# Attention prepared by groups of four heads, scores of two heads at a time in fp32r row tiles

## The diff under test

Queries and keys are prepared by groups of four heads: their columns in the projection are ordered by group, the first group is rotated and normalised before the score loop together with the second, the third and fourth inside the loop. The first attention's input LayerNorm of the LayerNorm becomes one LayerNorm with a corrected variance; its gain goes into the weights, its offset and the projection's bias into one row, added by one more product. A group's rows are transposed in float32 (8 transposes), split into a high and a low fp32r part, and placed by 24 DMAs as three parts of 16 rows for each head and side, two heads in one tile at partitions 0 and 64. The negated maxima come by DMA too, as two parts, for each half of the tokens. Two heads' products go to two banks of one pair, taken in turn from three pairs; one reduction takes two heads' maxima, and the mask is added in two 64-row halves. The exponentials' steps follow the maxima of their half by two steps; the products for them are formed as those for the maxima below.

```diff
-BATCH = 2
-PARTS = 6 * HD
-SHIFT = 3
+ROW = HD * 2 * GH
+PARTS = 3 * HD
+SHIFT = 2
+STRIPE = 64
+LAG = 2
...
-        stacked_xt = sb("stacked_xt", [P, 2 * GH * T], BF16)
+        stacked_xt = sb("stacked_xt", [P, GH * T], F32R)
...
+            dve.tensor_scalar(vareps[:, mine], meanvar[:, mine, 1], 1.0 + EPS, EPS * EPS, ALU.mult, ALU.add).then_inc(s["var"], 1)
+            link(dve, "dve", dve.tensor_scalar(xnorm[:, mine], meanvar[:, mine, 1], EPS, None, ALU.add))
+            link(dve, "dve", dve.reciprocal(xnorm[:, mine], xnorm[:, mine]))
+            link(dve, "dve", dve.tensor_tensor(xnorm[:, mine], xnorm[:, mine], meanvar[:, mine, 1], ALU.mult))
+            dve.tensor_scalar(xnorm[:, mine], xnorm[:, mine], D * HD ** -0.5, None, ALU.mult).then_inc(s["squares"], 1)
+
...
+                for c in range(KC):
+                    for gb, cols in gained_columns:
+                        act.activation(cols(w_qkv[0], c), cols(qkv_raw, c), ACT.Copy, scale=in_gb[:, gb, c:c + 1]).then_inc(s["w_hi"], 1)
+                act.activation(w_out[0], wo_raw, ACT.Copy).then_inc(s["w_hi"], 1)
...
+        exp_at, exp_step = {}, []
+        for unit in range(GROUPS * NU):
+            g, i = unit // NU, unit % NU
+            t = max(exp_step[-1] + 1 if unit else 0, g * NU + (FIRST if i < FIRST else NU) + LAG)
+            exp_at[t] = unit
+            exp_step.append(t)
+        STEPS = exp_step[-1] + 1
+
...
+        turn_at = {}
+        for g in range(GROUPS):
+            turn_at[g * NU + FIRST] = ("neg", g, 0)
+            turn_at[g * NU + NU] = ("neg", g, 1)
+            if g:
+                for n in range(NHALF):
+                    turn_at[(g - 1) * NU + (2 * n + 1 if g == 1 else 3 * n + 3)] = ("stack", g, n)
+        for g in range(GROUPS):
+            for n in range(NHALF):
+                t = exp_step[g * NU + (FIRST if n == 0 else NU) - 1] + 4
+                assert t not in turn_at
+                turn_at[t] = ("o", g, n)
...
+            place_ones(sp, s, 0)
+            place_ones(sp, s, 1)
+            for n in range(NHALF):
+                place(sp, s, 0, n, slice(n * HALF, (n + 1) * HALF))
+            for g in range(GROUPS):
+                shift(sp, s, g, 0)
+                if g + 1 < GROUPS:
+                    if g + 1 == 2:
+                        sp.wait_ge(*s.after("v_proj", TB // 2))
+                        place_ones(sp, s, 2)
+                    if g + 1 == 3:
+                        sp.wait_ge(*s.after("e_scores", 2 * NU))
+                    place(sp, s, g + 1, 1, slice(0, T))
+                shift(sp, s, g, 1)
+
+        def place_ones(sp, s, i):
+
+            for slot in range(2):
+                row = STRIPE * slot + PARTS
+                sp.dma_start(stacked[i][row:row + SHIFT, 1, :, :].rearrange("p i (r c) -> p (i r) c", c=P).bitcast(F32),
+                             bcast(ones[0:SHIFT, :].bitcast(F32), 1, 2 * T // P)).then_inc(s["ones_in"], 16)
+
+        def place(sp, s, g, n, cols):
+
+            sp.wait_ge(*s.after("stack_hi", 2 * g + n + 1))
+            sp.wait_ge(*s.after("stack_lo", 2 * g + n + 1))
+            for pair in range(2):
+                for slot in range(2):
+                    for side, parts in enumerate(((turned_hi, turned_hi, turned_lo), (turned_lo, turned_hi, turned_hi))):
+                        row = GH * HD * side + HD * (2 * pair + slot)
+                        for i, part in enumerate(parts):
+                            to = STRIPE * slot + HD * i
+                            sp.dma_start(stacked[g % 3][to:to + HD, side, pair, cols].bitcast(F32), part[row:row + HD, cols].bitcast(F32))\
+                              .then_inc(s[f"second_in{pair}" if n > g else f"stack_in{pair}"], 16)
+
+        def shift(sp, s, g, n):
+
+            sp.wait_ge(*s.after("neg_copied", 2 * g + n + 1))
+            for j in range(GH):
+                row = STRIPE * (j % 2) + PARTS
+                sp.dma_start(stacked[g % 3][row:row + SHIFT, 0, j // 2, n * HALF:(n + 1) * HALF].bitcast(F32),
+                             neg_rows[SHIFT * j:SHIFT * (j + 1), :].bitcast(F32)).then_inc(s["shift_in"], 16)
+
...
+        def sines(pool, s, kind, g, n):
+
+            pool.wait_ge(*s.after("table", NHALF if kind == "attn0" else 1))
+            pool.wait_ge(*s.after("taken", 4 * (n + 1)))
+            if g:
+                pool.wait_ge(*s.after("rotated", 2 * (g - 1) + n + 1))
+            first, second = twins(kind, of_group(qk_tok, g, n))
+            to_first, to_second = twins(kind, by_sin[n])
+            by_first, by_second = table_twins(kind, sine, n)
+            pool.tensor_tensor(to_first, second, by_first, ALU.mult)
+            pool.tensor_tensor(to_second, first, by_second, ALU.mult).then_inc(s["sines"], 1)
+
...
+        def take_act(act, s, b):
+
+            act.wait_ge(*s.after("proj", b + 1))
+            act.activation(qk_tok[:, b, :], banks[b][:], ACT.Copy).then_inc(s["taken"], 1)
+
...
+        def stack_act(act, s, g, n):
+
+            act.wait_ge(*s.after("stack_turned", 2 * g + n + 1))
+            if g:
+                for pair in range(2):
+                    act.wait_ge(*s.after(f"stack_in{pair}", landed(g - 1)))
+                    if g == 1:
+                        act.wait_ge(*s.after(f"second_in{pair}", landed(0)))
+            act.activation(turned_hi[:, n * HALF:(n + 1) * HALF], stack_bank(g, n)[:], ACT.Copy).then_inc(s["stack_hi"], 1)
+
...
+        def cosines(dve, s, kind, g, n):
+
+            dve.wait_ge(*s.after("table", NHALF if kind == "attn0" else 1))
+            dve.wait_ge(*s.after("taken", 4 * (n + 1)))
+            dve.tensor_tensor(by_head(by_cos[n]), by_head(of_group(qk_tok, g, n)),
+                              bcast(cosine[:, 4 * n:4 * n + 4, :], 2, 2 * GH), ALU.mult).then_inc(s["cosines"], 1)
+
+        def rotate(dve, s, g, n):
+
+            dve.wait_ge(*s.after("cosines", 2 * g + n + 1))
+            dve.wait_ge(*s.after("sines", 2 * g + n + 1))
+            dve.tensor_tensor(of_group(qk_tok, g, n), by_cos[n], by_sin[n], ALU.add).then_inc(s["rotated"], 1)
+
...
+        def variance(dve, s, g, n):
+
+            dve.wait_ge(*s.after("squared", 2 * g + n + 1))
+            link(dve, "dve", dve.reduce_sum(head_stat[n][:].rearrange("p (b h) -> p b h", b=4), by_head(by_cos[n]), axis=AX_X))
...
+        def scale_heads(dve, s, g, n):
+
...
+            heads = by_head(of_group(qk_tok, g, n))
+            dve.tensor_tensor(heads, heads, bcast(head_stat[n][:].rearrange("p (b h) -> p b h", b=4), 3, HD), ALU.mult)\
+               .then_inc(s["scaled"], 1)
+
...
+        def stack_dve(dve, s, g, n):
+
+            dve.wait_ge(*s.after("stack_hi", 2 * g + n + 1))
+            q = slice(n * HALF, (n + 1) * HALF)
+            dve.tensor_tensor(turned_lo[:, q], stack_bank(g, n)[:], turned_hi[:, q].bitcast(F32), ALU.subtract).then_inc(s["stack_lo"], 1)
+
...
+            for n in range(NHALF):
+                cosines(dve, s, kind, 0, n)
+                rotate(dve, s, 0, n)
                 if kind == "attn0":
+                    sum_heads(dve, s, 0, n)
+                    centre(dve, s, 0, n)
+            if kind == "attn0":
+                for n in range(NHALF):
+                    variance(dve, s, 0, n)
+                    scale_heads(dve, s, 0, n)
+                    gain_first(dve, s, n)
+            for n in range(NHALF):
+                stack_dve(dve, s, 0, n)
+            for n in range(NHALF):
+                cosines(dve, s, kind, 1, n)
+            for n in range(NHALF):
+                rotate(dve, s, 1, n)
+            if kind == "attn0":
+                for step in (sum_heads, centre, variance, scale_heads):
+                    for n in range(NHALF):
+                        step(dve, s, 1, n)
+            dve.wait_ge(*s.after("taken", TB))
...
+                if g < GROUPS:
+                    b, c, k0, w = MAX_UNITS[u]
+                    for pair in range(2):
+                        job = 2 * t + pair
+                        dve.wait_ge(*s.after("scores", job + 1))
+                        dve.reduce_max(row_max[:, b, GH * g + 2 * pair:GH * g + 2 * pair + 2, c], rings[ring_of["max", job]][:, :, 0:w],
+                                       axis=AX_X).then_inc(s["maxed"], 1)
+                    if u == FIRST - 1:
+                        negate(dve, s, g, 0)
+                    if u == NU - 1:
+                        negate(dve, s, g, 1)
+                    ahead = g + 2
+                    if ahead < GROUPS:
+                        if u == 3:
+                            for n in range(NHALF):
+                                cosines(dve, s, kind, ahead, n)
+                        if u == 4:
+                            for n in range(NHALF):
+                                rotate(dve, s, ahead, n)
+                        if kind == "attn0" and u == 5:
+                            for n in range(NHALF):
+                                sum_heads(dve, s, ahead, n)
```

(108 more changed lines are left out.)

896 lines of the change are left out of this document (402 added, 494 removed).

## The computation

```python
x = x + 0.5 * ffn(layernorm(x), W1, W2, W3)      # silu gate, Walsh-Hadamard transform, down projection
x = x + attention_0(layernorm(x), ...)           # 16 heads of 16, causal, over 1024 tokens
x = x + 0.5 * ffn(layernorm(x), W1, W2, W3)
x = x + 0.5 * experts(layernorm(x), ...)         # 16 experts, top 4
x = x + attention_1(layernorm(x), ...)           # 16 heads of 16, causal, over 1024 tokens
x = x + 0.5 * experts(layernorm(x), ...)

def attention_0(x, ...):
    q = layernorm(x, qn_g, qn_b) @ Wq + bq
    k, v = split(layernorm(x, kvn_g, kvn_b) @ Wkv + bkv)
    q, k = rotary(q, x), rotary(k, x)            # rotation scaled by the norm of the token's x
    q, k = layernorm(q, ln_g, ln_b), layernorm(k, ln_g, ln_b)    # per head
    w = softmax(causal(q @ k.T / 4))
    return (w @ v) @ Wo + bo

def attention_1(x, ...):                         # q, k, v of one projection with bias
    q, k = rotary(q), rotary(k)
    return softmax(causal(q @ k.T / 4)) @ v
```

## Baseline

| what | value |
|---|---|
| time, median of 3 runs (lowest to highest) | 1313.19 us (1312.94 to 1317.55) |
| the profiled execution: its span | 1314.6 us |
| busy share of the span: PE, DVE, ACT, POOL | 85%, 67%, 40%, 33% |
| TensorE, the first feed-forward part's last product ends; first score product of the first attention | 104 us; 196 us |
| TensorE, first product of the next stage after the first attention | 384.5 us |
| TensorE, the experts' last transposes; first transpose of the second attention's queries and keys | 764 us; 813 us |
| TensorE, last of these transposes; first product of the next stage after the second attention | 823 us; 1006.6 us |
| 290 to 330 us (inside the first score loop): busy PE, DVE, ACT, POOL | 35.1, 28.5, 22.6, 5.6 us of 40 |
| 90 to 200 us (preparation, first attention): busy PE, DVE, ACT, POOL | 47.1, 86.0, 27.6, 44.1 us of 110 |

### Its profile

One profiled execution on the slowest core, in us unless ns is written; L12 is line 12 of the kernel. 1 busy time (PEld: TensorE's weight loads), 2 busy tenths in 40 slices (PEclk: granted clock), 3 DMA queues, 4 the chain that ended last, 5 costly groups with the idle time before them and its releaser, 6 DMA issues. The chain is left out here.

```text
span 1314.6 us, 17328 instructions
## 1 busy us (share of the span) xinstructions
PE 1112.0 (85%) x6088; PEld 779.4 (59%) x6088; DVE 879.6 (67%) x1585; ACT 529.9 (40%) x818; POOL 440.2 (33%) x434
## 2 busy tenths in 40 slices
PE   4995327998899979999999955799888899999997
PEld 3784224443357848777777844344433587777775
DVE  5466789677443447777777769966743577777775
ACT  3333125665643333333333321566565333333332
POOL 2024343330000105555554434432001355555452
PEclk9998658999899989999999977898989799999999
DMA  3100000000010012112222200000000221122210
GB/s 137 51 1 1 0 1 1 2 1 1 1 37 13 0 59 71 70 65 76 80 80 80 54 0 0 1 1 18 32 1 0 98 64 67 70 80 80 80 56 32
DMA packets 19867, 51.38 MB, mean 39 GB/s; under 512 B 6320, under 2 KB 10304, under 8 KB 19808
## 3 DMA queue, kind: packets, MB, share of 16 engines
q1 hardware_dynamic: 18784, 50.29, 11.4%
q10 hardware_dynamic: 1024, 0.30, 0.1%
HBM read 49.41 MB, written 1.18 MB: 38 GB/s over the span
## 5 line engine op out<-in xcount | busy, mean ns | idle before, releaser
L815 POOL TENSOR_TENSOR arena<-arena 128x512 f32<-128x512 f32 x128 | 165.3, 1292 | 305.5 <-DVE arena L799 262.1
L756 DVE TENSOR_TENSOR hid_lo<-arena,hid_hi 128x512 fp32r<-128x512 f32 x128 | 148.4, 1159 | 144.1 <-ACT hid_hi L772 143.0
L1200 DVE TENSOR_REDUCE row_max<-all_banks 128x1 f32<-128x512 f32 (+3 forms) x384 | 191.2, 550 | 73.2 <-PE all_banks L1351 46.0
L772 ACT ACTIVATE hid_hi<-arena 128x512 fp32r<-128x512 f32 x128 | 81.2, 634 | 311.0 <-POOL arena L815 308.7
L392 PE MATMUL all_banks<-xt_hi,wr_hi 128*128 128x512 f32 x512 | 201.3, 393 | 2.0 <-DVE xt_lo L327 2.0
L392 PE MATMUL all_banks<-xt_lo,wr_hi 128*128 128x512 f32 x512 | 200.3, 391 | 0.0
L392 PE MATMUL all_banks<-xt_hi,wr_lo 128*128 128x512 f32 x512 | 200.2, 391 | 0.0
L1039 ACT ACTIVATE arena<-all_banks 128x1024 f32<-128x1024 f32 (+1 forms) x192 | 153.6, 813 | 100.3 <-PE all_banks L1366 77.7
L392 PE MATMUL all_banks<-hid_hi,wr_hi 128*128 128x512 f32 x256 | 103.4, 404 | 20.2 <-DVE hid_lo L756 20.2
L392 PEld LDWEIGHTS all_banks<-xt_hi,wr_hi 128*128 128x128 f32 x512 | 96.9, 189 | 25.5 <-issue 3.0
L392 PEld LDWEIGHTS all_banks<-xt_lo,wr_hi 128*128 128x128 f32 x512 | 97.0, 189 | 20.2
(11 more groups left out here) (207 smaller groups left out, 1938.7 us busy)
## 6 DMA issues: line engine op xcount, KB each, us to landing
arena<-in_moe_w SPq DMA_DIRECT2D x32, 770.0 KB, 5.7
arena<-score_rows SPq DMA_DIRECT2D x32, 512.0 KB, 4.2
arena<-in_attn_wqkv SPq DMA_DIRECT2D x2, 768.0 KB, 5.1
x<-in_x SPq DMA_DIRECT2D x1, 1024.0 KB, 6.2
arena<-in_w1t SPq DMA_DIRECT2D x1, 1024.0 KB, 8.7
arena<-in_w3t SPq DMA_DIRECT2D x1, 1024.0 KB, 11.2
arena<-in_w2t SPq DMA_DIRECT2D x1, 1024.0 KB, 14.4
out<-x SPq DMA_DIRECT2D x1, 1024.0 KB, 4.5
```

Of the source, the lines that this page charges most:

```text
L756: dve.tensor_tensor(hid[u % 2][1][:], m_scaled[u % 2], hid[u % 2][0][:].bitcast(F32), ALU.subtract)\
L772: act.activation(hid[u % 2][0][:], m_scaled[u % 2], ACT.Copy).then_inc(s["hid_hi"], 1)
L815: pool.tensor_tensor(m_scaled[u % 2], m_hid[u % 2], score_wide[par][:, n * HALF:(n + 1) * HALF], ALU.mult)\
L1200: dve.reduce_max(row_max[:, b, GH * g + j, c:c + 1], banks[max_bank(job)[0]][:, 0:w], axis=AX_X)\
```

## On the chip

| | before | after |
|---|---|---|
| time, median of 4 runs each (lowest to highest) | 1314.76 us (1312.94 to 1317.55) | 1332.36 us (1331.04 to 1335.20) |
| the profiled execution: span, mean granted TensorE clock | 1314.6 us, 0.93 | 1329.2 us, 0.88 |

A forecast was written before the change was run, and what follows sets the result against it. The prediction took VectorE to bound the score loops after the change, and subtracted 61 us of preparation and 63 us of loops from 1313 us: about 1190 us, range 1145 to 1250.

The forecast's parts named there:

- The preparation: Both attentions before the first score product: 52 us in the first, 38 instead of 59 in the second; 40 + 21 us saved.
- The score loops: Loops of both attentions, about 188 and 180 us before: 30 and 33 us taken off.
- The split: Preparation saving by attention: 40 us in the first, 21 us in the second.
- the strongest way to a slower kernel: Placement by 24 small DMAs a group, 48 for the first: at 2 us each 96 us, ending near 1340 us.
- the sum of the likeliest case: Whole kernel, preparation and loop savings taken off: 1313 - 61 - 63, about 1190 us.
- VectorE then bounds the loop: Score loops: with paired products and 64 bfloat16 transposes per group become 8, VectorE replaces TensorE (busy 35 of 40 us) as limit.
- The first half: Score loops on TensorE: two heads' products in separate 64-row tiles should run side by side; no separate time given.
- 15 us of reductions saved in each attention: Score loops on VectorE: reducing two heads together saves 96 x 152 ns = 15 us per attention.
- 18 us of preparation in the first: First attention's score loop: preparing later groups costs some 18 us of VectorE time, set against the savings.
- The reduction's saving: VectorE's maxima in the loops: 152 ns fixed cost per reduction, saved by reducing two heads together.
- times of the loop at the old clock: Score loops: starting times of about 188 and 180 us, TensorE busy 35 of 40 us; no term for the clock.

## Looking back

### Why the prediction was wrong

The forecast was 1190 us (1145 to 1250), with a chance of 0.08 for slower; the kernel took 1332.36 us against 1314.76. The preparation came out as forecast. The score loops, put at 63 us shorter, became 73 us longer. Four things are told below; one of them, the count of DMA issues, was separated by an experiment and accounts for 38 of the 142 us between forecast and result, and alone for more than the 17.6 us of slowing.

- **Preparation: right.** The forecast took 61 us off by preparing one group of four heads ahead of the scores in place of all sixteen. Measured from the last transposes to the first score product, the first attention went from 91.9 to 45.9 us and the second from 58.8 to 44.2: 60.6 us, with the placement's first wait included. The split was off (46 and 15 for 40 and 21), the sum was not. But this stretch ends at the first score product, which needs only the first pair's 12 of the 48 placements: the waits for the other 36 fall into the loops.

- **The main cause of the slower time: 48 single DMA issues ahead of each first group.** SyncE issues one placement every 0.63 us, so 48 of them take 30 us; the first two waits of TensorE for them are 8.45 and 6.87 us. The second group's copy may overwrite the source tile only when the last of them has read it; that wait idles ScalarE for 22.3 us, VectorE behind it for 13.25 and TensorE for 12.3. With the first group alone placed by 8 DMAs of 48 rows for each half in place of 24 of 16 rows, the same bytes, the kernel took 1294.4 us, 0.985 of the kernel before (0.981 to 0.989). The 32 issues saved in each of the two attentions are together worth 38 us; these rows are not the right ones, so this is the time of such a change and not the change itself.

- **The step that failed there: a price taken from the landing, and no price in the sum.** The prediction named these small DMAs as the strongest way to a slower kernel, at 2 us each from the spacing of landings in the prologue, 96 us for the first placement and an end near 1340 us. The price was three times too high: the measured spacing is 0.63 us. The time came near to that figure by luck, because other terms failed too. And it was left to the chance of 0.08 for a slower kernel: the sum of the likeliest case had no price for the chain that 30 us of issues start inside the loop. The rows that it read give each load's time from its own issue, and not the distance of landings; the distance of issues stood in the same trace, 0.5 us in its first rows on ScalarE's queue and at most 0.7 behind them:

```profile
0.75 0.44 ACTq L167 DMA_DIRECT2D ident<-in_ident  x1
...
1.22 0.45 ACTq L168 DMA_DIRECT2D arena<-in_hadamard  x1
...
1.70 0.45 ACTq L169 DMA_DIRECT2D arena<-in_mask_qk  x1
```

  The Trainium skill ("DMA: Bandwidth & Descriptors", section "Issuing engines are not separate DMA queues") says of the time that the sequencer takes to initiate a DMA that it "is usually small relative to the DMA itself". For one DMA this case shows 0.63 us against landings of 2.0 to 2.4 us; but the landings overlapped and the issues did not, so 48 issues took 30 us, more than any landing.

- **"VectorE then bounds the loop": wrong, TensorE still does.** The forecast held that two heads' products in separate 64-row tiles run side by side, which would leave VectorE as the limit, and took 63 us off the loops; the terms that it priced for this, 15 us of reductions saved in each attention against 18 us of preparation in the first, do not add up to that. The first half held: in the third group 24 products of 484 ns each took 5.9 us of busy time. But a pair of 512 columns held TensorE for 0.50 us, where two in a row had held it for 0.60. In that group, at nearly equal clocks (0.96 before, 1.00 after), TensorE's busy time went from 38.47 to 32.87 us and VectorE's from 29.98 to 26.86; the group from 41.7 to 38.3 us. TensorE fell by 15% and stayed in front. With maxima over 128 columns only, VectorE's work in equal steps halved (13.3 to 6.4 us) and the steps gave 1.6 of 18.7 us; with TensorE filled as well, VectorE at 14.5 in place of 27.2 us changed a group from 42.57 to 42.52 us. The reduction's saving itself was read rightly, 147 ns on a pair of 512 columns; it lay off the path there. (The run with the short maxima alone took 1319.1 us as a whole, 13 less, of which 9.3 in the two first groups, where VectorE also prepares the next.) The Trainium skill ("TensorEngine Tiling (Array Packing)", section "Theoretical Speedup") gives up to 2x for a side of at most 64. The trace shows less, with the format changed as well, from 96 rows of bfloat16 to 48 and 50 of fp32r: the busy time of the score products in a third group went from 28.3 us (13.9, 0.8 and 13.6 by line) to 21.1 us (10.3, 0.3, 8.7 and 1.8), and the weighing, untouched, stayed at 10 us.

- **A clock that the forecast left out.** It took times of the loop at the old clock, 0.92. After the change TensorE was busy 5.9 of the 24 us from 148 to 172 us at a granted clock of 0.50, and over the first loop the clock averaged 0.76, with 1.00 being the full 2.4 GHz; so TensorE was busy 166.2 us for less work, against 164.4 before. Equal third groups took 38.3 us at 1.00 in the first attention and 47.0 us at 0.68 in the second. With the weighing cut to 128 columns the clock stayed at 0.50 from 140 to 360 us and the kernel took 1336.78 us; with unused dense products it held 1.00 from 240 to 340 us, but these lengthened a full-clock group from 38.3 to 42.6 us and the kernel took 1347.14 us. The clock's loss is seen; the runs found no way to win it back for less than it costs.

- **The order of the closing steps: a smaller cause.** Weighing ahead of the pairs' products makes TensorE wait 0.7 to 1.0 us for ScalarE in steps behind the last maxima, which took 3.75 us each at the low clock. With the weighing put last, as it was before, the kernel took 1.0065 of the kernel before in place of 1.0145, some 10 us less, with executions from 1309.8 to 1331.8; these differ in their clock too, so how much the order gives by itself stays open.

Open is how the remaining gap of the loops divides between the clock and TensorE's own work, since each run that changed one moved the other. A placement of the right rows by few DMAs was not tried, nor one with the issues shared among engines; the run with 8 DMAs for a half shows a time, not a form.

### What to carry to other kernels

Count the DMAs that one engine issues in a row ahead of a wait, and price them by their issue spacing, which was 0.63 us here from 32 to 96 KB; the landings overlapped and the issues did not. Follow the source tile too: whoever may not overwrite it until the last DMA has read it hands the delay on to the engines behind. Before a second engine is called the new limit, work out what the present one still has to do per step at the clock that the lighter loop will have: here a group with 15% less busy time of TensorE became 8% shorter near the full clock (41.7 to 38.3 us), and an equal group at a clock of 0.68 took 47.0 us.

### What the hardware showed that was not expected

- SyncE issued a DMA every 0.63 us whether it carried 16 rows (32 or 64 KB) or 48 rows (96 KB): 48 from 139.6 to 169.9 us, and 16 in 10.14 us.
- Less work on TensorE went with a lower clock: the run with the weighing cut to 128 columns, one execution, had the lowest mean clock of all, 0.81, against 0.88 for the change and 0.93 before. The same eight weighing products took 1.05 us at the full clock and 1.91 us in the closing steps after the change.
- Time and clock of one and the same program went together between executions: with the weighing last, 1309.8 us at a mean clock of 0.902 and 1328.5 us at 0.887. Which of the two moves the other is not shown.
